# Latent attention: the first half's keys and queries ahead of the feed-forward's second down product, early maxima for eight heads, and five weight fetches moved between attention steps

**Trace summary.** One profiled execution on the slowest core, in us unless ns is written; L12 is line 12 of the kernel. 1 busy time (PEld: TensorE's weight loads), 2 busy tenths in 40 slices (PEclk: granted clock), 3 DMA queues, 4 the chain that ended last, 5 costly groups with the idle time before them and its releaser, 6 DMA issues.

```text
span 778.4 us, 10678 instructions; the slowest of 8 cores (762.1 to 778.4 us)
## 1 busy us (share of the span) xinstructions
PE 649.7 (83%) x4002; PEld 379.1 (49%) x4002; DVE 403.2 (52%) x836; ACT 282.3 (36%) x457; POOL 139.9 (18%) x231
## 2 busy tenths in 40 slices
PE   7999986688999999559956989998976899656988
PEld 5357864134444578414433557445654244443556
DVE  2776344779898134548742523733124787435212
ACT  2822121055777612205633621072000277420610
POOL 4504013112731001301121220110001112121100
PEclk8999988589999999858986999799596599967999
DMA  8820025501000000850043032003003100342000
GB/s 244 249 70 1 0 28 60 64 4 60 2 2 3 1 1 1 161 83 2 2 50 34 2 42 41 1 2 49 14 0 48 14 2 3 40 53 29 3 1 13
DMA packets 27634, 28.82 MB, mean 37 GB/s; under 512 B 8264, under 2 KB 24136, under 8 KB 26944
## 3 DMA queue, kind: packets, MB, share of 16 engines
q1 hardware_dynamic: 26512, 25.66, 18.7%
q0 software_dynamic: 1072, 2.49, 2.1%
HBM read 13.64 MB, written 0.26 MB: 18 GB/s over the span
## 4 chain that ended last, share of the span: by engine, by line
PE 68%; DVE 14%; DMA 7%; ACT 4%; issue 3%; SPq 2%; POOL 1%; ACTq 0%; DVEq 0%
PE score L666 18%; PE pv L866 10%; PE score L842 9%; PE row L666 8%; PE row L791 8%; DVE peaks L1246 6%; PE row L939 5%; DMA stacks<-part 5%; SPq L647 2%; DMA stacks<-peak_part 2%; PE row L673 2%; PE row L877 1%; DVE exact L1359 1%; PE score L1031 1%; DVE heads_out L1203 1%
## 5 line engine op out<-in xcount | busy, mean ns | idle before, releaser
L1246 DVE TENSOR_REDUCE peaks<-row 128x1 f32<-128x512 f32 (+3 forms) x352 | 201.8, 623 | 78.1 <-PE row L791 38.6
L1486 ACT ACTIVATE probs<-score 128x1024 f32<-128x1024 f32 (+1 forms) x168 | 165.2, 984 | 86.6 <-PE score L842 63.8
L791 PE MATMUL row<-stacks 96*128 96x512 bf16 (+3 forms) x352 | 123.9, 419 | 40.3 <-DMA stacks<-part 36.3
L666 PE MATMUL score<-nT,wide 128*128 128x256 f32 x432 | 111.8, 414 | 7.4 <-issue 3.5
L842 PE MATMUL score<-stacks 99*128 99x256 bf16 (+1 forms) x672 | 109.3, 279 | 8.7 <-DMA stacks<-peak_part 8.2
L866 PE MATMUL pv<-probs,values 128*17 128x256 f32 (+1 forms) x1344 | 102.8, 378 | 6.5 <-ACT oT L1507 5.0
L666 PEld LDWEIGHTS score<-nT,wide 128*128 128x128 f32 x432 | 86.6, 206 | 29.5 <-issue 17.5
L842 PEld LDWEIGHTS score<-stacks 99*128 99x128 bf16 x672 | 59.6, 100 | 63.4 <-issue 47.0
L791 PEld LDWEIGHTS row<-stacks 96*128 96x128 bf16 x352 | 35.9, 104 | 79.7 <-DVE peaks L1246 34.8
L1302 DVE SCALAR_TENSOR_TENSOR silu_g<-silu_g,score 128x512 f32<-128x512 f32 x28 | 19.2, 687 | 98.8 <-ACT silu_g L1523 60.5
L1638 POOL TENSOR_TENSOR peak_rest<-peak_rest,peak_part 8x128 f32<-8x128 f32 x44 | 18.4, 418 | 285.8 <-ACT peak_rest L1499 285.7
(11 more groups left out here) (180 smaller groups left out, 743.0 us busy)
## 6 DMA issues: line engine op xcount, KB each, us to landing
stacks<-part SPq DMA_DIRECT2D x81, 128.0 KB
stacks<-peak_part SPq DMA_DIRECT2D x132, 2.0 KB
stacks<-in_ff_ug SPq DMA_DIRECT2D x1, 2048.0 KB, 14.4
stacks<-part POOLq DMA_DIRECT2D x15, 128.0 KB, 5.5
stacks<-in_ff_down SPq DMA_DIRECT2D x1, 1024.0 KB, 10.1
wide<-in_mod_in SPq DMA_DIRECT2D x1, 1024.0 KB, 8.4
wide<-in_mod_up SPq DMA_DIRECT2D x1, 1024.0 KB, 11.0
wide<-in_mod_down SPq DMA_DIRECT2D x1, 1024.0 KB, 13.6
```

The lines of the kernel that those rows point to most:

```text
L666: last = nc.tensor.matmul(dst, w, v, start=i == 0, stop=i == len(pairs) - 1)
L791: last = nc.tensor.matmul(b.t[:, 0:keys - k0], queries(l, s, g)[0:STACK, h, t * P:t * P + P], keys_of(l)[0:STACK, head_of_keys(kind, h), k ...
L1246: ins = nc.vector.tensor_reduce(peaks[:, m // 4 % 2, h % 4, t:t + 1], b.t[:, 0:keys], AX.X, ALU.max, negate=True)
L1486: nc.scalar.activation(probs[:, n % 2, :, q0:], b.t[:, :, :].rearrange("p a (b t) -> p (a b) t", b=2)[:, :, q0:], ACT.Exp, scale=(8.0 if M ...
```

**Starting point.**

| | us |
|---|---|
| median of 2 runs (778.09 to 782.1) | 780.09 |
| the profiled execution's own time | 780.53 |
| its span on the slowest core, 4 | 778.4 |
| spans of the other cores | 762.1 to 771.1 |
| TensorE busy | 649.7 (83%) |
| VectorE busy | 403.2 (52%) |
| transfers on the chain of waits | 7% |

**Task.**

```python
# layer 3
h = fwht(layernorm(x) * SU_ug) / 64
up, gate = h @ W_up.T * s_up, h @ W_gate.T * s_gate
x = x + fwht(silu(gate) * up * SU_dp) / 64 @ W_down.T * s_down
# layer 4: 16 heads of 16, 512 keys, not causal
c = rotary(layernorm(x) @ W_c + b_c)            # 256 -> 64
q, k, v = split(c @ W_d + b_d, 3)               # 64 -> 3 * 256
x = x + softmax(q @ k.T / 4) @ v @ W_o + b_o
# layer 6, "shared": one key and value head for 16 query heads; its weights are the ones fetched
```

**Change tried.** The stretch after the first span of attention gets an order written by hand instead of one merged from two lists: the first half's latent keys and queries are projected, parted and copied ahead of the second half's down product, and the second half's keys ahead of its queries. The maxima over the first keys are taken early for eight heads, not four, and these stages stand within that stretch. The five transfers of layer 6's weights (512, 256, 256, 16 and 512 KB), which SyncE issued right after the second down product and ahead of the copies of the parts, are issued one by one after the steps 66, 70, 74, 78 and 82, in layer 4's attention.

```diff
-SPLIT = {4: 4, 6: 4}
+SPLIT = {4: 8, 6: 4}
...
+def latent_ahead():
...
+    return [("hid", 3, 0, 0), ("stats", 3, 1), ("hid", 3, 0, 1), ("norm", 3, 1), ("hid", 3, 0, 2), ("nT", 3, 1), ("hid", 3, 0, 3),
+            ("hid", 3, 1, 0), ("down", 3, 0), ("added", 3, 0), ("stats", 4, 0), ("norm", 4, 0), ("hid", 3, 1, 1), ("nT", 4, 0),
+            ("hid", 3, 1, 2), ("c", 4, 0), ("hid", 3, 1, 3), ("projection", 4, 0, "k"), ("projection", 4, 0, "q"),
+            *parts(0, "k", "rest"), *parts(0, "q", "rest"), ("values", 4, 0), *parts(0, "k", "second", "parted"),
+            *parts(0, "q", "second", "parted"), ("down", 3, 1), ("added", 3, 1), ("stats", 4, 1), ("norm", 4, 1), ("nT", 4, 1),
+            ("c", 4, 1), ("projection", 4, 1, "k"), *parts(1, "k"), *early(0, 4), ("projection", 4, 1, "q"), *parts(1, "q", "rest"),
+            *early(4, 6), *parts(1, "q", "second", "parted"), *early(6, 8), ("values", 4, 1)]
...
+    for i in range(5):
+        gaps.setdefault(2 * (FIRST[4, 0, 0] + 4 * i + 2) + 1, []).append(("fetch_shared", i))
...
-    after = {0: merged(late2, onward(2, 1), 7), 1: merged(late4, between, 0),
+    after = {0: latent_ahead(), 1: merged(late4, between, 0),
...
-        else:
+        elif g != 1:
             plan += [("early", n) for n in range(a, b) if split(n)]
...
-                    if name == "added" and args == [3, HALVES - 1]:
+                    if name == "fetch_shared":
...
-                        fetch(shared_in, "all", whole([(sh_q, "sh_q"), (sh_o, "sh_o"), (sh_k, "sh_k"), (sh_v, "sh_v"),
-                                                       (sh_rot, "sh_rot")]))
+                        pair = [(sh_q, "sh_q"), (sh_o, "sh_o"), (sh_k, "sh_k"), (sh_v, "sh_v"), (sh_rot, "sh_rot")][args[0]]
+                        fetch(shared_in, "all", whole([pair]))
```

More of the change, by code:

```diff
@@ L209, in first_half_ahead, with parts, early @@
             *parts(1, "k", "second", "parted"), ("memory", 2, 0), *early(6, 8), *parts(1, "q"), ("values", 2, 1)]
+def latent_ahead():
+    def parts(s, what, *names):
+        return [(name, 4, s, what) for name in names or LEVELS]
+    def early(a, b):
+        return [("early", FIRST[4, 0, 0] + n) for n in range(a, b)]
+    return [("hid", 3, 0, 0), ("stats", 3, 1), ("hid", 3, 0, 1), ("norm", 3, 1), ("hid", 3, 0, 2), ("nT", 3, 1), ("hid", 3, 0, 3),
[5 more added lines that the diff above has]
+            *early(4, 6), *parts(1, "q", "second", "parted"), *early(6, 8), ("values", 4, 1)]
 def make_plan():
```

**Forecast.** Between the attention spans TensorE's chain, then transfers were taken to bound the kernel, with VectorE the new limit after the change; 8 us from an earlier first late maximum plus 1 us from split heads gave 771 us, range 765 to 777.

**After the run.** New time over old: 0.9877, so faster.

| | before | changed |
|---|---|---|
| median, us | 779.78 (10 runs, 773.86 to 784.31) | 770.89 (12 runs, from 766.62) |
| ratio to before | | 0.9877, 95% interval 0.9832 to 0.9922 |
| profiled execution, us | 780.53 | 769.92 |
| its span on the slowest core | 778.4 (core 4) | 767.8 (core 5) |
| median of the spans on dies 0 and 1 | 768.2 and 767.1 | 760.7 and 763.5 |

The changed kernel takes 8.9 us less. Some executions of it took up to 824.26 us, with a die at a lower clock; the ratio leaves them out.

What follows compares the result with a forecast made beforehand.

Steps and rivals of the forecast that it cites:

- Transfers end the waits before the change, since weights and all copies are queued at once: Between the attention spans: TensorE waits 9.16 and 4.60 us for copies queued with 1.5 MB of weights; both should nearly go.
- The second half's transpose stays where it is: Before layer 4's attention: projections moved ahead about use up what the earlier norm saves, so the transpose stays near 318.5 us.
- VectorE becomes the limit, and the first late maximum comes 8 us sooner: Behind the second half's transpose: VectorE's work sets the pace, first late maximum at 335 us against 343.18, 8 us gained.
- Eight heads split save 2.3 us of late maxima, of which 1 may be kept: Late maxima: eight of fourteen full ones (0.63 us) become half ones (0.34 us), 2.3 us less, perhaps 1 us kept.
- The weight fetches between steps cost nothing: Layer 6's weight transfers, moved between steps, should cost nothing since they fall where the DMA engines idle.
- Together 9 us: Whole kernel: 8 us from the earlier first late maximum and 1 us from split heads make 9 us.
- The way to a slower end: From the second transpose: clock 0.50, query projection held up, 3 us per fetch, 786 us; over 2% slower had chance 0.03.

**Why the time came as forecast, and where the sum behind it did not.**

The main cause: the change copies the first half's keys and queries under the second down product and the second half's keys ahead of its queries, so the score rows of layer 4 no longer wait for transfers. Before, TensorE waited 13.0 us for these copies on the mean of 16 cores (8.2 to 19.4); in the changed kernel no core waits for them. Measured from the first feed-forward product behind the first attention to the first score product of layer 4, on 16 cores each, this stretch falls from 87.3 to 82.0 us on the mean and from 94.2 to 83.2 us on the worst core; the rest of the kernel stays as it was (412.3 and 412.6 us behind it). With the new order and the early maxima for eight heads, but the weight fetches where they had been, the stretch was 80.8 us; with the fetches moved alone, 85.7. The order does it. The time of the kernel fell from 779.78 to 770.89 us.

Point by point:

- *Transfers end the waits before the change, since weights and all copies are queued at once.* Right. The waits of 9.16 and 4.60 us for copies are gone. What the weights do in it was seen too simply: with the weights alone taken out of the queue the first wait went or shrank to 3.3 us at most, and the second grew to between 8.2 and 10.7 us, as the second half's keys still land behind the remaining copies.
- *The second half's transpose stays where it is.* Right: it was put 51.7 us behind the stretch's start, and came between 51.2 and 53.2 us.
- *VectorE becomes the limit, and the first late maximum comes 8 us sooner.* The direction was right, the limit was not, and this is the term that was mis-sized. The maximum came 3.5 us sooner on the mean of the cores (76.9 to 73.4 us), and 3.7 between the slowest cores of the two profiles (76.4 to 72.6). From the second half's transpose to it the forecast had 16.5 us (318.5 to 335); it took 21.3 on the mean. The sum added VectorE's work and took products at full clock. But VectorE was busy for 10.5 us only of the 22.6 from 320 us to the first late maximum. VectorE and TensorE wait for each other: the query projection stands behind early products that go at the pace of the maxima, and VectorE then idles 2.57 us for it and 1.57 us for the values. With the queries projected right behind the keys and the early maxima last, the same work brought the stretch to 77.4 and 78.3 us. And the clock is 0.50, that is 1.2 GHz, from the 3.69 us wait for the norm on: four products that had taken 1.03 us took 2.05. With TensorE kept busy through that wait the stretch was 2.4 us shorter, at 79.5, and the granted clock over the 11 us behind it 0.75 instead of 0.54. By the Trainium skill, TensorE: Matmul & The Clock Gate, section What's actually happening, throttled is the default state and activity releases it; the trace agrees, with 1.10 us for the same products behind the filled wait.
- *Eight heads split save 2.3 us of late maxima, of which 1 may be kept.* Measured 1.9 us behind the first late maximum. Left unweighed was what the early ones cost ahead of it: with four heads split the stretch was 79.4 and 79.9 us, so the further four heads cost about 2 us more than they save.
- *The weight fetches between steps cost nothing.* Right: from the first score product of layer 4 to the next norm's transpose, where the fetches now run, it is 41.2 us before and 41.0 after, on the mean of 16 cores.
- *Together 9 us.* The time fell by 8.9, but the stretch by 5.4 on the mean core, and the mean of the cores' times by 5.1 (767.0 to 761.9 us, over 12 and 13 executions). The metric is the slowest core, and that one stood 9.2 us above the mean before and 4.9 after. Part of this is seen: before, the copies went at 124 to 199 GB/s according to the core, the stretch varied by 11.7 us and was longest where TensorE waited longest for copies (94.2 us with 19.4 of waits, 82.5 with 8.2), and in one of the two profiles the slowest core was the one with the longest stretch; after, it varies by 2.8. In the other profile the slowest core had lost its time behind the stretch, at a lower clock (0.78 from 500 to 560 us against 0.97 on the changed kernel's slowest core), so how much of the 4.3 us the stretch's spread explains stays open. The forecast met the time by luck: a term too large by 4.5 us stood in for an effect that was not in it.
- *The way to a slower end* put 3 us on each fetch and half the clock throughout. The clock did fall, and early products did hold up the query projection, though behind VectorE's maxima and not behind late copies; the fetches cost nothing.

On a chip with a lower clock two variants gained less than their stretches say: ratio to before 0.9983 with four heads early, 0.9907 with the queries first, against 0.9807 and 0.9794 on a calm one, though the intervals of each pair overlap. The parts behind the stretch were longer there (424.2 us on the median core with four heads early, 412.7 on the calm chip). No profile of the kernel before was taken beside them, and the cause stays open.

**What to carry to other kernels.**

When a stage is fed by transfers in two halves, send the first half as soon as its data are there, under work that still has to be done, so that the second half starts into an empty queue; moving a large fetch away alone only moved the wait. Work put into a wait is free only if it stands behind what the next stage needs in each engine's order: early maxima ahead of a projection and a values product cost more than they saved. And where the slowest of eight cores is the metric, a stage that waits on a full transfer queue can cost its worst core's wait and not the mean one (19.4 us against 13.0 here): read such a wait on every core.

**What the runs showed of the hardware.**

The same copies from SBUF to SBUF, 24 of 128 KB, moved at different rates on the cores of one execution of the kernel before: 124 to 199 GB/s by core over its two profiles, in the slices in which the DMA engines were busy throughout and the weights had gone by, while weights from HBM went at 300 to 413 GB/s in the same queue. In the changed kernel they went at 121 to 128 GB/s on all 16 cores, and at 111 to 121 with the weight fetches alone moved. So the waits went although the copies became no faster. What sets the rate was not found.

By the Trainium skill, Trainium Kernel Development and Optimization, section Key Constraints, transfers issued by SyncE and GpSimd share the same 16 DMA engines and interleave. The trace agrees: GpSimd's key copies took 5.4 to 13.9 us to land, by core, with the first half's copies and the weights queued by SyncE, and 4.6 to 5.2 us in the changed kernel, where the first half's copies had ended before them.
